# VectorE's residual sum moved between two reciprocals, and position matmuls moved ahead of three embedding tiles

### What is the reference?

```python
h = embed_tok[input_ids] + pos_emb[position_ids]          # text: 32 x 77 x 192
for i in range(5):
    q, k, v = split(h @ c_attn_w[i] + c_attn_b[i])         # 12 heads of 16
    w = (q @ k.T) * scale * causal - 10000 * (1 - causal) + ext_mask
    a = softmax(w) @ v
    a = a @ c_proj_w[i] + c_proj_b[i]
    n = layernorm(h + a, ln1_w[i], ln1_b[i])
    m = gelu(n @ c_fc_w[i] + c_fc_b[i]) @ mlp_proj_w[i] + mlp_proj_b[i]
    h = layernorm(n + m, ln2_w[i], ln2_b[i])
tok = layernorm(concat(cls, patches @ W.T + b)) * gamma + beta   # image: 32 x 82 x 192
h = concat(tok, h)                                         # 32 x 159 x 192
h = h + relative_attention(layernorm(h), position_embeds, ...)
h = h + ffn(layernorm(h))
```

### Which lines change?

In three item slots of a group (0, 2 and 3), the residual sum leaves `first_norm` and is issued inside `attend`, between its two reciprocals, where a weighted item and a projected tile share the slot; elsewhere it stays in `first_norm`. At the seam TensorE's three late embedding tiles move behind the first joint item's position matmuls, two of them behind the last transpose of the item's input too, and VectorE's three `embed_norm` calls move behind its copies of the positions; GpSimd's, ScalarE's and SyncE's orders stay.

```diff
--- before.py
+++ after.py
@@ -57,6 +57,7 @@
 DOWN_AT = {0: (-2, 2), 2: (-2, 3), 3: (-2, 4), 4: (-1, 0), 6: (-1, 1)}
 VALUE_AT = {1: (0, 2), 4: (0, 3), 5: (0, 4), 6: (1, 0), 7: (1, 1)}
 UP_AT = {1: 0, 2: 1, 3: 2, 5: 3, 6: 4, 7: 5}
+SUM_FIRST = (0, 2, 3)
 RESIDUAL_AT = {1: (0, 1), 4: (2,), 6: (3, 4)}
 POOL_SHIFT = (1, 4, 5, 6, 7)
 
@@ -275,6 +276,14 @@
 
         def embedded(s, j):
             return j + 1 if s == 0 else NTL + s
+
+        def summed_first(s, j):
+
+            for i in SUM_FIRST:
+                lag, tile = PROJECT_AT[i]
+                if tile == j:
+                    return 0 <= G * (s - lag) + i - 3 < G * STEPS
+            return False
 
         def turn_bank(which, j):
             return 2 if which == "n" and j < 3 else 3
@@ -1439,9 +1448,7 @@
             need(pe, eu_ok, 16, 0)
             need(pe, tw_ok, 6, 0)
             position_pair(0, 0)
-            embed_tile(EMBED_LAST)
             position_pair(0, 1)
-            embed_tile(EMBED_LAST + 1)
             need(pe, pos_dve, 0, 1)
             need(pe, pos_act, 0, 1)
             position_pair(0, 2)
@@ -1451,12 +1458,14 @@
             need(pe, pos_act, 0, 2)
             left_positions(0, 0)
             need(pe, xt_ok, 4, 0)
-            need(pe, eu_ok, EMBED_LAST + 2, 0)
+            need(pe, eu_ok, EMBED_LAST, 0)
             left_positions(0, 1)
-            embed_tile(EMBED_LAST + 2)
+            embed_tile(EMBED_LAST)
             need(pe, left_dve, 1, 0)
             need(pe, left_act, 1, 0)
             turn(4)
+            embed_tile(EMBED_LAST + 1)
+            embed_tile(EMBED_LAST + 2)
 
             need(pe, v_sb, STEPS - 1, NTL)
             need(pe, r1_ok, STEPS - 1, NTL)
@@ -1847,12 +1856,17 @@
                 V.tensor_tensor(sc[:, k, :, :], sc[:, k, :, :], mx[:, k, :].unsqueeze(2).broadcast_to([TXT, NH, TXT]),
                                 ALU.subtract).then_inc(shifted_dve.sem, 1)
 
-            def first_norm(s, j):
-                m, l, k = tile_rows(j), s // GROUPS, (NTL * s + j) % 2
+            def first_sum(s, j):
+                m = tile_rows(j)
                 need(dve, pj_ps, s, j + 1)
                 need(dve, hb_ok, s, j + 1)
                 need(dve, u1_ok, s, j)
                 V.tensor_tensor(r1[0:m, :], bank[7][0:m, 0:D], hb[0:m, j, :], ALU.add).then_inc(r1_ok.sem, 1)
+
+            def first_norm(s, j):
+                m, l, k = tile_rows(j), s // GROUPS, (NTL * s + j) % 2
+                if not summed_first(s, j):
+                    first_sum(s, j)
                 need(dve, r1_ok, s, j + 1)
                 V.bn_stats(st1[0:m, :], r1[0:m, :]).then_inc(st1_ok.sem, 1)
                 need(dve, st1_ok, s, j + 1)
@@ -1900,6 +1914,12 @@
                 need(dve, pv_ps, 0, n + 1)
                 need(dve, aT_sb, 0, n)
                 V.reciprocal(rden[:, 0:TXT], pe_out[:, 2 * TXT:3 * TXT]).then_inc(rden_ok.sem, 1)
+                step = (n + 3) % G
+                if step in SUM_FIRST:
+                    lag, j = PROJECT_AT[step]
+                    project = (n + 3) // G + lag
+                    if is_group(project):
+                        first_sum(project, j)
                 V.reciprocal(rden[64:128, TXT:2 * TXT], pe_out[0:64, TXT:2 * TXT]).then_inc(rden_ok.sem, 1)
                 need(dve, rden_ok, 0, 2 * n + 2)
                 need(dve, pj_ps, s - 1, min(NTL, ((i + 1) * TXT - 1) // 128 + 1))
@@ -2018,14 +2038,14 @@
             need(dve, pv_ps, STEPS - 1, G)
             need(dve, pj_ps, STEPS - 1, NTL)
             copy_positions(0, 0)
-            embed_norm(EMBED_LAST)
+            copy_positions(0, 2)
+            copy_positions(0, 4)
             embed_finish(EMBED_LAST - 2)
-            copy_positions(0, 2)
-            embed_norm(EMBED_LAST + 1)
             embed_finish(EMBED_LAST - 1)
-            copy_positions(0, 4)
             copy_left(0, 0)
             copy_left(0, 1)
+            embed_norm(EMBED_LAST)
+            embed_norm(EMBED_LAST + 1)
             embed_norm(EMBED_LAST + 2)
             for e in range(EMBED_LAST, ETL):
                 embed_finish(e)
```

### What did one profiled run look like?

The page is one execution under the profiler, slowest core; times in us unless marked ns, Lnnn a source line. Parts: engine busy times, 40 slices in busy tenths (PEclk is TensorE's granted clock), DMA queues, the critical chain, the costliest instruction groups (busy, mean ns, idle before and its releaser), DMA issues.

```text
span 1928.8 us, 66079 instructions
## 1 busy us (share of the span) xinstructions
PE 1812.8 (94%) x24670; PEld 1352.1 (70%) x24670; DVE 1458.5 (76%) x3742; ACT 1333.9 (69%) x3003; POOL 1344.5 (70%) x1766
## 2 busy tenths in 40 slices
PE   5799999999999999999999999968899999999988
PEld 3677777777777777777777777735566666666666
DVE  4788888888888888888888887646666656665642
ACT  2487778777887777877777776136676767677752
POOL 6788888888888888888888887625555545554443
PEclk8799999999999999999999999989999999999989
DMA  7100000200002000020000010357656655565520
GB/s 238 44 28 17 19 18 20 73 17 19 17 20 74 17 20 19 17 74 18 19 20 17 17 31 27 122 159 198 172 149 154 163 148 151 153 164 148 140 61 17
DMA packets 114854, 144.57 MB, mean 75 GB/s; under 512 B 10033, under 2 KB 102475, under 8 KB 110145
## 3 DMA queue, kind: packets, MB, share of 16 engines
q1 hardware_dynamic: 113342, 137.89, 25.9%
q0 software_dynamic: 1200, 2.46, 0.4%
HBM read 66.88 MB, written 54.51 MB: 63 GB/s over the span
## 4 chain that ended last, share of the span: by engine, by line
PE 64%; DVE 17%; issue 10%; POOL 4%; ACT 3%; DMA 2%; SPq 2%; DVEq 0%; POOLq 0%; ACTq 0%
PE bank L1240 11%; PE bank L1317 6%; PE bank L1631 4%; PE bank L1149 4%; PE bank L1320 4%; DVE rden L1903 3%; DVE rden L1902 3%; PE bank L1159 3%; PE bank L1620 2%; DVE ej L2043 2%; PE bank L1571 2%; PE bank L1639 2%; PE bank L1523 2%; PE bank L1355 2%; PE bank L1623 2%
## 5 line engine op out<-in xcount | busy, mean ns | idle before, releaser
L681 POOL TENSOR_TENSOR sc_all<-sc_all,ext_all 77x924 f32<-77x924 f32 x160 | 316.5, 1978 | 28.8 <-DVE sc_all L1837 21.3
L936 ACT ACTIVATE pv_all<-bank 77x462 f32<-77x462 f32 x320 | 159.0, 548 | 165.5 <-PE bank L1159 164.8
L1240 PE MATMUL bank<-wc,gel 128*128 128x192 f32 (+1 forms) x1200 | 219.3, 333 | 25.8 <-DVE r L1855 22.2
L1837 DVE TENSOR_TENSOR sc_all<-bank,cst 77x924 f32<-77x924 f32 x160 | 178.3, 1114 | 70.8 <-PE bank L1149 68.8
L1015 ACT ACTIVATE ej<-ej,mn 128x159 f32<-128x159 f32 x480 | 198.3, 418 | 45.3 <-DVE mn L2043 45.1
L1240 PEld LDWEIGHTS bank<-wc,gel 128*128 128x128 f32 (+1 forms) x1200 | 192.5, 186 | 43.1 <-issue 38.8
L686 POOL TENSOR_TENSOR sc_all<-sc_all,mx 77x924 f32<-77x924 f32 x100 | 173.0, 1730 | 32.4 <-DVE mx L1842 32.3
L1842 DVE TENSOR_REDUCE mx<-sc_all 77x12 f32<-77x924 f32 x160 | 176.1, 1101 | 6.0 <-POOL sc_all L681 5.9
L1159 PEld LDWEIGHTS bank<-cst,sc_all 77*77 77x77 f32 x1920 | 158.4, 150 | 15.1 <-issue 9.9
L1159 PE MATMUL bank<-cst,sc_all 77*77 77x77 f32 x1920 | 161.3, 234 | 7.2 <-DVE sc_all L1837 7.1
L930 ACT ACTIVATE sc_all<-sc_all 77x924 f32<-77x924 f32 x160 | 156.0, 975 | 1.3
(11 more groups left out here) (191 smaller groups left out, 4904.9 us busy)
## 6 DMA issues: line engine op xcount, KB each, us to landing
pos_in<-pos_scratch SPq DMA_DIRECT2D x32, 954.0 KB, 5.6
pos_scratch<-pv_all SPq DMA_DIRECT2D x64, 285.0 KB, 4.6
pos_scratch<-pos_odd SPq DMA_DIRECT2D x64, 285.0 KB, 4.4
pv_all<-v_out SPq DMA_DIRECT2D x80, 115.5 KB
pos_scratch<-at_all SPq DMA_DIRECT2D x64, 142.5 KB, 3.4
pos_in<-pos_scratch SPq DMA_DIRECT2D x32, 238.5 KB, 6.0
row<-in_rows SPq DMA_DIRECT2D x5, 672.0 KB, 5.2
pat<-in_patches SPq DMA_DIRECT2D x21, 153.0 KB
```

The source lines that it names most:

```text
L681: nc.gpsimd.tensor_tensor(sc[:, k, :, :], sc[:, k, :, :], e.broadcast_to([TXT, NH, TXT]), ALU.add).then_inc(biased.sem, 1)
L1240: last = mm(bank[7][0:m, 0:D], gel[:, c, cols], wc2[:, l % 2, c * D:(c + 1) * D], start=(c == 0), stop=(c == MH - 1))
L1837: V.tensor_tensor(dst, src, msk, ALU.mult).then_inc(masked.sem, 1)
```

### What were the times without the change?

| | |
|---|---|
| median of 3 runs | 1932.43 us (1928.85 to 1933.06) |
| the profiled execution's own time | 1930.59 us |
| its span in the profile | 1928.8 us |
| TensorE matmul busy, of the span | 1812.8 us (94%) |
| VectorE busy | 1458.5 us (76%) |
| ScalarE busy | 1333.9 us (69%) |
| GpSimd busy | 1344.5 us (70%) |
| chain that ended last | PE 64%, DVE 17%, issue 10%, POOL 4%, ACT 3%, DMA 2%, SPq 2% |

### Faster or slower?

The kernel needs nearly the same time, 0.38% less.

| | before | after |
|---|---|---|
| median | 1930.3 us, 6 runs (1928.85 to 1933.06) | 1922.9 us, 6 runs (1920.75 to 1925.09) |
| ratio | | 0.9962, 95% interval 0.9951 to 0.9973 |
| the profiled execution: its own time, its span | 1930.59 us, 1928.8 us | 1925.09 us, 1923.3 us |
| PE busy | 1812.8 us | 1810.1 us |
| DVE busy | 1458.5 us | 1456.4 us |

The change makes the kernel faster by 7.4 us, 0.38%. In the new file each line of TensorE's text stage stands 9 further down: L1240, the second projection, is L1249; L1200, the value matmul, is L1209; L1159, the transposes of the weights, is L1168; L1149, the scores, is L1158. VectorE's residual sum is L1864, its product L1926, its mask of the scores L1846.

What follows compares the result with a forecast made beforehand. The prediction took TensorE to set the text stage's pace. From 1932.4 us it took off 19 for the sum's waits, added 5 given back and 0 for the seam: 1918 us, range 1907 to 1931.

Steps and rivals of the forecast that it cites:

- What bounds the text stage: Text stage: TensorE sets the pace, idle only for small gaps, the largest being 19.1 us in 51 waits for VectorE's residual sum.
- The wait that the sum causes: Second projection, items 0, 2 and 3: sum about 0.96 us earlier, so nearly all 19.1 us of TensorE's waiting can go.
- What is given back: Items after the changed ones: TensorE runs closer behind VectorE and gives back a quarter to a third, about 5 of 19 us.
- The way it could have been slower: About 100 instances: sum waits for its projection, delaying second reciprocal and product 0.1 to 0.3 us; about 1940 us; slower 0.09.
- The seam: Seam: positions' matmuls come earlier, but SyncE first issues image rows until 1266.30 us; counted 0, within 1 us.

### Why the prediction's direction and range held, and which term of its sum failed

The main cause of the measured outcome: the early sum ends TensorE's stop in item 0, which makes a text group 0.42 us shorter (mean of groups 3 to 18; there are 20 groups); in items 2 and 3 it ends the stops too, but TensorE then waits the same time in item 4, because VectorE has no slack from item 2 to item 4 (busy 18.74 of 19.53 us, with no wait among its rows behind the first). With the sum moved in item 0 alone the kernel took 1919.85 us against 1930.53 us (ratio 0.9948, interval 0.9934 to 0.9962); with it moved in items 2 and 3 alone, 1927.75 us (0.9993, 0.9982 to 1.0003).

- **What bounds the text stage.** The prediction took TensorE as the pace-setter of the whole stage. The rows speak for that outside items 2 to 4, where VectorE was busy for 88% and 80% of the time and TensorE's matmuls for 98% and 99%. From the mask of item 2 to the maximum of item 4 VectorE was busy 18.74 of 19.53 us before the change, and after it the same stretch lasted 19.52 us. The Trainium skill's page "Perfetto Trace Analysis", section Optimization Strategy, says that the most-contended engine can change from one regime of a kernel to the next; here it changes inside each group of 58 us, which the busy shares of the whole run (TensorE 94%, VectorE 76%) hide and a table by stretch shows.
- **The wait that the sum causes goes away.** The prediction said that the sum would come about 0.96 us earlier, more than the longest wait of 0.7 us, so that nearly all of 19.1 us of waiting could go. It did: in one item 0 whose rows were compared, the sum started 0.97 us after the projection's last matmul had ended before the change and 0.04 us after it, and that wait is no longer among TensorE's in the text stage. The value of the gap was even larger than the wait shows: from the last matmul's start ahead of the second projection to the projection's own start it was 0.47, 0.60 and 0.80 us in items 0, 2 and 3, and 0.11, 0.11 and 0.07 after (means of 16 groups), 1.58 us a group in place of the 0.95 us that 19.1 us over 20 groups would be.
- **What is given back: the step that failed.** The prediction put it at a quarter to a third, 5 us of 19, on the ground that TensorE would run closer behind VectorE. That TensorE would catch up with VectorE was right; how much it would give back, and where, was not: of 1.47 us gained in a group 1.04 came back, 71%, which is all of what items 2 and 3 had won (0.56 + 0.48) and nothing of item 0's 0.43. The prediction noted that the value matmul, which reads VectorE's product (the weighted values times the reciprocals), is not in the three changed items, and stopped there; it is in item 4, right behind them. Its wait grew from 4.6 to 12.1 us, and the wait of TensorE's transposes for VectorE's mask of the scores from 0.7 to 5.3 us; in item 4 alone the two grew from 0.4 to 7.6 and from 0.4 to 4.7 us. That the wait in item 4 is VectorE's queue was shown by taking work off it: with the sum moved in all three items and VectorE's subtraction of the row maxima in item 3 cut to one head of twelve (1.12 to 0.24 us), the kernel took 1901.8 us against 1930.29 us (ratio 0.9857, interval 0.984 to 0.9873), and the two waits fell to 4.8 and 1.1 us. The same cut in the kernel before took 1928.21 us (0.999, 0.9981 to 1.0).
- **Why item 0 keeps its gain.** After it VectorE waits for TensorE: ahead of its mask in item 2 it stood idle for 1.08 us before the change and 0.87 us after. With that idle time left, VectorE's queue does not stop TensorE's lead there.
- **The way it could have been slower.** The prediction feared that the sum, now inside the item's chain, would wait for its projection in about 100 instances. That is all sums of the stage; the change moves three of the five in a group. In the trace after, the sum started 0.04 us behind the projection's last matmul in one item 0, and the waits of VectorE from 180 to 1160 us list none for the projection.
- **The seam.** The prediction counted 0 within 1 us, since the queue issues the image rows ahead of the positions in either kernel. With the seam alone changed the kernel took 1930.24 us (1.0005, 0.9995 to 1.0014).
- **The total.** The prediction's terms gave 1918 us; measured were 1922.9 us, a gain of 7.4 us in place of 14. Two terms were too small, with opposite signs: the stops that went were worth 29 us in 20 groups (1.47 us each) and not 19, and 21 us came back (1.04 us each) and not 5. That the time still fell inside the range is in part luck, as the two errors offset each other. What was left, 0.42 us a group in 20 groups, is 8.4 us, inside the interval of the measured gain (0.9951 to 0.9973 of 1930.3 us, 5.2 to 9.5 us).

### What carries over to other kernels?

A wait that you can take away is worth only what the waiting engine finds free behind it: follow the releasing engine to its next idle time, and if it has none before the next place where the two meet, the wait moves there. Here the item with 3.8 us of the waiting, followed by idle time of VectorE, gave the whole gain, and the two items with 15.3 us gave none. Where two engines take turns at being the limit, removing a wait and removing work can each be worth nearly nothing alone: here a ratio of 0.9993 for the sum moved in items 2 and 3, and 0.999 for 0.9 us less of VectorE's work in item 3. With both in place, and the sum moved in item 0 too, a group fell by 1.30 us, of which item 0 alone makes 0.44. The two without item 0's part were not run together; that the other 0.86 us are theirs follows from the steps from item to item, in which item 0's gain stays at 0.43 us.

### What was not expected of the hardware?

A recorded wait of TensorE understated what the stop cost. These are the second projection's matmuls in item 0 with the matmul ahead of them, before the change:

```profile
609.80 0.27 PE L1261 MATMUL bank<-cst,x 128*128 128x128 f32 x1
610.28 2.19 PE L1240 MATMUL bank<-wc,gel 128*128 128x192 f32 x12 [0.20 <-DVE r L1855]
```

and after it:

```profile
609.00 0.27 PE L1270 MATMUL bank<-cst,x 128*128 128x128 f32 x1
609.11 2.12 PE L1249 MATMUL bank<-wc,gel 128*128 128x192 f32 x12
```

The rows show 0.20 us idle, but the second projection's first matmul started 0.48 us after the start of the one ahead of it (610.28 - 609.80), and 0.11 us after it (609.11 - 609.00) when nothing stopped it: the stop also ended the overlap with the matmul ahead, so 0.20 us of idle time cost 0.37 us. In items 0, 2 and 3 (means of 16 groups) the recorded idle time was 0.19, 0.32 and 0.57 us, and without the stop the start came 0.36, 0.49 and 0.73 us sooner behind the one ahead: 0.16 or 0.17 us more each time, the overlap of one matmul of 0.27 us whose follower starts after 0.11 us. Here starts of matmuls, compared between two traces, gave the price, and the idle column a lower bound.
